# Vision tower layer on one core: keys stacked by halves, queries partly issued from ScalarE, idle products moved

**Profile.** How to read it: one execution, slowest core, us unless ns; L and a number is a source line. 1 busy time by engine, 2 the same in 40 slices (tenths; PEclk the granted TensorE clock), 3 DMA queues, 4 the chain that set the end, 5 groups by cost and what they waited for, 6 DMA issues and landing times. The chain is left out here.

```text
span 408.8 us, 7426 instructions
## 1 busy us (share of the span) xinstructions
PE 379.3 (93%) x2850; PEld 207.1 (51%) x2850; DVE 267.6 (65%) x466; ACT 216.1 (53%) x331; POOL 128.5 (31%) x109
## 2 busy tenths in 40 slices
PE   7989997889699999999999989899898999999996
PEld 7744344435278643645434434354464554664654
DVE  0025677641887979798798694367597775576571
ACT  1127423526733424777777888694756353454350
POOL 1009961000255111130353274311345162072070
PEclk9999999969999579799999999899999999999999
DMA  7980000300053581000000004645209116700101
GB/s 256 434 351 2 2 2 0 103 1 1 0 148 86 124 212 44 13 3 14 2 16 2 14 15 84 144 151 183 94 0 199 34 32 200 213 3 1 27 2 26
DMA packets 15518, 33.10 MB, mean 81 GB/s; under 512 B 7084, under 2 KB 7340, under 8 KB 14972
## 3 DMA queue, kind: packets, MB, share of 16 engines
q1 hardware_dynamic: 11592, 30.47, 24.9%
q10 hardware_dynamic: 3892, 2.17, 1.8%
HBM read 21.35 MB, written 1.18 MB: 55 GB/s over the span
## 5 line engine op out<-in xcount | busy, mean ns | idle before, releaser
L1092 DVE TENSOR_REDUCE small<-ps 128x1 f32<-128x512 f32 (+3 forms) x160 | 91.7, 631 | 18.4 <-PE ps L1481 17.6
L849 ACT ACTIVATE early<-ps 128x1024 f32<-128x1024 f32 (+3 forms) x96 | 74.3, 809 | 37.0 <-PE ps L1501 35.7
L883 ACT ACTIVATE early<-ps 128x512 f32<-128x512 f32 x96 | 56.5, 599 | 61.2 <-PE ps L1557 54.9
L1557 PE MATMUL ps<-QT,KT 64*128 64x512 f32 x384 | 70.2, 410 | 1.9 <-ACT early L883 1.9
L1481 PE MATMUL ps<-KT,QT 64*128 64x512 f32 (+3 forms) x192 | 62.0, 449 | 0.2
L1270 PE MATMUL ps<-work,params 128*128 128x512 f32 (+2 forms) x104 | 46.5, 643 | 9.2 <-DVE work L964 3.1
L1557 PEld LDWEIGHTS ps<-QT,KT 64*128 64x128 f32 x384 | 38.3, 184 | 26.8 <-issue 17.5
L1501 PE MATMUL ps<-QT,KT 64*128 64x512 f32 (+3 forms) x192 | 49.3, 414 | 1.9 <-ACT early L849 1.6
L565 POOL TENSOR_SCALAR_AFFINE_SELECT early<-early 128x512 f32<-128x512 f32 x32 | 20.5, 641 | 92.8 <-ACT early L849 92.8
L1517 PE MATMUL ps<-early 128*32 128x512 f32 (+3 forms) x384 | 44.0, 539 | 0.3 <-ACT work L820 0.3
L1217 DVE TENSOR_TENSOR work<-early,ps 128x512 f32<-128x512 f32 x48 | 31.4, 684 | 12.8 <-ACT early L883 10.2
(11 more groups left out here) (190 smaller groups left out, 596.0 us busy)
## 6 DMA issues: line engine op xcount, KB each, us to landing
early<-routing_weights SPq DMA_DIRECT2D x64, 128.0 KB, 3.2
early<-in_x SPq DMA_DIRECT2D x2, 2304.0 KB, 17.0
early<-in_x SPq DMA_DIRECT2D x2, 2048.0 KB, 13.6
QT<-high SPq DMA_DIRECT2D x16, 128.0 KB, 2.6
QT<-high SPq DMA_DIRECT2D x8, 256.0 KB, 4.8
QT<-low SPq DMA_DIRECT2D x8, 256.0 KB, 5.4
KT<-kparts SPq DMA_DIRECT2D x12, 128.0 KB, 2.8
work<-in_rope SPq DMA_DIRECT2D x2, 512.0 KB, 4.2
```

The lines of the kernel that those rows point to most:

```text
L849: act.activation(PT[:, G % 4, 2 * a:2 * a + 2, 0:w], ps[:, bank:bank + 2, 0:w], ACT.Exp, scale=float(HD) ** -0.5).then_inc(probs_ready, 1)
L883: act.activation(silu1[:, n % 4, :], ps[:, n % 3, :], ACT.Silu).then_inc(silu_ready, 1)
L1092: dve.tensor_reduce(dst, src, AX.X, ALU.max).then_inc(maxed, 1)
L1557: return pe.matmul(ps[:, bank, :], w[rows, q, i, :], cut(t[b], c)[rows], start=term == 0, stop=term == 2)
```

**Old kernel.**

| what | value |
|---|---|
| median of 3 runs | 411.1 us |
| profiled execution, its own time | 410.55 us |
| its span in the trace | 408.8 us |
| TensorE busy | 379.3 us, 93% |
| VectorE busy | 267.6 us, 65% |
| ScalarE busy | 216.1 us, 53% |
| GpSimd busy | 128.5 us, 31% |
| mean granted TensorE clock | 0.957 |

**Task.**

```python
# mixer, its end
y = y @ C_w.T
out = y * silu(res) @ out_w.T + out_b
out = out + xconv
mean = out.mean(axis=(0, 1))
var = jnp.mean((out - mean) ** 2, axis=(0, 1))
out = (out - mean) * rsqrt(var + 1e-05) * gamma + beta
# attention
h = rmsnorm(x, ln1_w)
q, k, v = h @ wq.T, h @ wk.T, h @ wv.T       # by heads
q = q * cos + rotate_half(q) * sin
k = k * cos + rotate_half(k) * sin
scores = einsum('bhtd,bhsd->bhts', q, k) / sqrt(16)
scores = where(causal, scores, -1e30)
att = softmax(scores, axis=-1)
y = einsum('bhts,bhsd->bhtd', att, v)
```

**Patch.** Five edits. The keys of sample 0 are placed by halves of the tokens: the first half as soon as its low part is there, the second under a semaphore of its own, which TensorE awaits only where a unit needs it. The second query group of sample 0 and all queries of sample 1 are issued on ScalarE's queue, between its roundings of high parts. In the mixer, `HOLD_FOR[3]` becomes 12 instead of 2. Ahead of the scores 16 idle products stand instead of 28. One such product follows each of the slots 10 to 22.

```diff
@@ -47,8 +47,9 @@
 TURNS = DUOS * DTURNS
 LATE_MOVES = (1,)
 HOLD = 8
-HOLD_FOR = (3, 6, 8, 2, 4, 6)
-VALUES_AT, HOLD_SCORES = 2, 28
+HOLD_FOR = (3, 6, 8, 12, 4, 6)
+VALUES_AT, HOLD_SCORES = 2, 16
+HOLD_SLOTS = range(10, 23)
 WARM = 12
 EARLY_UPS = (6, 2, 1)
 LAG = DTURNS + 2
@@ -284,7 +285,7 @@
         rot_high = sem("rot_high"); rot_split = sem("rot_split")
         v_ready = sem("v_ready"); v_placed = sem("v_placed"); v_blank = sem("v_blank")
         pads_blank = sem("pads_blank")
-        keys_in = [sem(f"keys_in{b}") for b in range(BATCH)]; queries_in = [sem(f"queries_in{b}") for b in range(BATCH)]; max_staged = sem("max_staged"); max_placed = [sem(f"max_placed{i}") for i in range(2)]
+        keys_far_in = sem("keys_far_in"); keys_in = [sem(f"keys_in{b}") for b in range(BATCH)]; queries_in = [sem(f"queries_in{b}") for b in range(BATCH)]; max_staged = sem("max_staged"); max_placed = [sem(f"max_placed{i}") for i in range(2)]
         scores_ready = sem("scores_ready"); maxed = sem("maxed");
         ident_ready = sem("ident_ready"); max_turned = sem("max_turned"); negmax_ready = sem("negmax_ready")
         logits_t = sem("logits_t"); probs_ready = sem("probs_ready"); pv_done = sem("pv_done"); o_out = sem("o_out")
@@ -371,8 +372,8 @@
 
             return 4 + c + 2 * late if p == 0 else 2 * c + late
 
-        def stack_queries(queue, b):
-            for a in range(HEADS // KV):
+        def stack_queries(queue, b, banks=range(HEADS // KV)):
+            for a in banks:
                 src = CHAN * (b % 2) + 32 * a
                 for kind, part in ((1, high), (2, high), (3, low)):
                     queue.dma_start(QT[kind:P:4, b, a, :].bitcast(F32),
@@ -400,18 +401,19 @@
             sp.dma_start(cos_t, rope_d[0]).then_inc(rope_in, 16)
             sp.dma_start(sin_t, rope_d[1]).then_inc(rope_in, 16)
 
-            def stack_keys(b):
+            def stack_keys(b, cols=slice(0, TOK), landed=None):
                 src = CHAN * (b // 2) + 32 * (b % 2)
                 for kind, part in ((1, khigh), (2, klow), (3, khigh)):
-                    sp.dma_start(KT[kind:P:4, b, :].bitcast(F32),
-                                 part[src:src + 32, :].bitcast(F32)).then_inc(keys_in[b], 16)
+                    sp.dma_start(KT[kind:P:4, b, cols].bitcast(F32),
+                                 part[src:src + 32, cols].bitcast(F32)).then_inc(landed or keys_in[b], 16)
 
             sp.wait_ge(pads_blank, 9)
             sp.wait_ge(rot_split, 2)
-            stack_queries(sp, 0)
+            stack_queries(sp, 0, (0,))
+            sp.wait_ge(rot_split, 3)
+            stack_keys(0, slice(0, HALF))
             sp.wait_ge(rot_split, 4)
-            stack_keys(0)
-            stack_queries(sp, 1)
+            stack_keys(0, slice(HALF, TOK), keys_far_in)
             stack_keys(1)
             def maxima_to_queries(k):
 
@@ -763,6 +765,12 @@
                 if i == 0:
                     layer_deviation(2)
                     layer_deviation(3)
+                if i == 2:
+                    act.wait_ge(pads_blank, 9)
+                    act.wait_ge(rot_split, 2)
+                    stack_queries(act, 0, (1,))
+                if i == 3:
+                    stack_queries(act, 1)
             for u in range(UNITS):
                 m = cut(mix[:, u // 2, :], u % 2)
                 act.wait_ge(centered2, u + 1)
@@ -1463,6 +1471,8 @@
                     return
                 if unit_order.index((b, i)) in first_unit:
                     pe.wait_ge(keys_in[b], 16 * 3)
+                    if b == 0 and units[i][0] >= 4:
+                        pe.wait_ge(keys_far_in, 16 * 3)
                     pe.wait_ge(queries_in[b], 16 * 3 * HEADS // KV)
                 tb, s0, ns, heads = units[i]
                 nh = len(heads)
@@ -1610,6 +1620,8 @@
                     max_slot(n)
                     if VALUES_AT <= n < VALUES_AT + 2 * UNITS:
                         values(*divmod(n - VALUES_AT, 2))
+                    if n in HOLD_SLOTS:
+                        hold_clock(4, 1)
                 elif kind == "prob":
                     prob_unit(n)
                 else:
```

**After the run.** New time over old: 1.0251, so slower.

The changed kernel took 425.91 us (median of 3 runs, 419.76 to 426.16) against 411.1 us before; the ratio is 1.0251 with a 95% interval of 1.0159 to 1.0343. A second measurement beside the kernel before, later, gave 424.21 us and a ratio of 1.0333 (1.0265 to 1.0401). All ratios compare fast executions alone, so they aren't the quotients of the medians. The change costs about 3%, where 1.2% of gain was forecast.

The account below looks back on a forecast made before the run. Bounds: half-clock TensorE behind the scan at the mixer's end, VectorE's low parts before the first maximum, VectorE's pace in the scores. Savings 2.9 + 0.4 + 1.7 = 5.0 us gave 406.1 us, range 402.8 to 410.2.

Parts of the forecast that it names:

- The mixer: End of the mixer: ten added idle products fit TensorE's 3.08 us scan wait and keep the clock up, saving 2.9 us.
- The start of the scores: Before the first maximum: TensorE free 2.8 us sooner, halved keys early enough, low parts slipping 0.7 to 0.9; 0.4 us counted.
- Thirteen products cost nothing: Score slots: the thirteen products cost TensorE 3.0 us where VectorE sets the pace, so nothing.
- The clock is held: Scores: full clock instead of 16.70 us at half saves 2.2 us, discounted to 1.7 for doubt behind slot 22.
- the opposite case: Scores: TensorE idles 2 us or more, the clock falls; 5 us plus the lost 2.2, about 414 us; chance of slower 0.07.
- The 2.2 us that the prediction hoped for: Scores: VectorE, 83% busy at half clock for 16.70 us, would fit its 13.86 us in 14.5 at full clock.

**Why the prediction was wrong.**

The main cause: one idle product was put behind each of thirteen score units (a unit is what TensorE writes into one of three PSUM banks and VectorE then takes the maximum of; the text calls its place in the order a slot). The product takes longer than the time by which VectorE was the slower engine there. With fewer idle products ahead of the scores the clock also falls before the thirteen are reached, and at half clock each costs about three times as much, 0.90 us against 0.30. With the thirteen taken out of the changed kernel it took 412.7 us instead of about 425; with the 28 products ahead restored, 414.1; with both undone, 409.9, and the stretch between the first maximum and the first probability product went from 26.9 us back to 11.5.

**The mixer: right.** The prediction said that ten more idle products fit into a wait of 3.08 us, keep the clock and save 2.9 us on six instructions; by its own row, 1.98 us for four, the six would take 3.0 and the gain be 2.8. In the trace after, the six took 3.03 us instead of 5.78, and the way from their start to the idle products ahead of the scores shrank by 3.3 us (33.2 to 29.9). Alone in the kernel before, this edit gave a ratio of 0.9934 (0.9897 to 0.9971), which is 2.7 us: nothing is seen to be given back later.

**The start of the scores: the amount right, the keys wrong.** It said that of 2.8 us taken from TensorE only about 0.4 would be kept, since VectorE's low parts (the remainders of the rounded queries and keys, which it forms before its first maximum), delayed by transfer issues on ScalarE, come first. From the start of the idle products to the first maximum the changed kernel took 6.33 us and the kernel before 6.95: 0.6 kept. The low parts did slip, by 0.57 us instead of the 0.7 to 0.9 forecast: they ended 6.41 us behind the start of the idle products instead of 5.84. ScalarE issued three transfers ahead of the fourth rounding and six more, in 4.6 us, ahead of the last two; the prediction spoke of six in all. But it also said that the halved keys land early enough, and for a TensorE that comes 2.8 us sooner they did not: it stood idle for 1.12 us until their last transfer had landed at 123.06. No maximum came later by it, since VectorE was at its low parts until 124.7.

**Thirteen products cost nothing: wrong, the step that failed.** Two errors lie in it. The price was taken from a row of 28 products back to back, 0.23 us each. Between two units a product took 0.42 us at full clock, where it stands alone; its two weight loads begin only at the product itself, with 0.19 us ahead of the first in which no weights were loaded. The Trainium skill, TensorE: Matmul & The Clock Gate, section Part 2, says that TensorE pulls a weight load ahead of running products where the row groups don't conflict or it goes to the background buffer; no run here tells why these loads weren't earlier. And the slack was taken as unlimited because VectorE sets the pace. It is a number, though: with the product in place a unit cost TensorE 0.44 us and VectorE 0.56 in a typical place, so 0.12 us were free, and 0.42 were put in. The period went from 0.56 to 0.86. With 28 products ahead, so at full clock through all these slots, the stretch grew by 4.5 us, which is 0.35 for each of the thirteen (0.42 less 0.12 is 0.30).

At half clock the same loop in the changed kernel looks like this (timeline; L1485 and L1491 are a unit's products, L1403 is the idle one, L1100 the maximum):

```profile
145.43 0.34 PE L1485 MATMUL ps<-masks 64*128 64x128 bf16 x2
...
145.58 0.67 PE L1491 MATMUL ps<-KT,QT 64*128 64x384 f32 x1
146.17 0.50 PEld L1403 LDWEIGHTS ps<-params 128*128 128x128 f32 x2 [0.33 <-issue]
146.18 0.79 PE L1403 MATMUL ps<-params 128*128 128x128 f32 x2
146.28 0.56 DVE L1100 TENSOR_REDUCE small<-ps 128x1 f32<-128x384 f32 x1 [0.92 <-PE ps L1491]
146.90 0.13 PEld L1485 LDWEIGHTS ps<-masks 64*128 64x128 bf16 x2 [0.22 <-DVE small L1100]
146.90 0.34 PE L1485 MATMUL ps<-masks 64*128 64x128 bf16 x2
```

The unit takes 0.75 us (145.43 to 146.18), the idle product 0.72 (to 146.90), and VectorE idles 0.92 of every 1.47 us. With the thirteen taken out, and the clock at half all the same, the same units look like this:

```profile
132.79 0.34 PE L1485 MATMUL ps<-masks 64*128 64x128 bf16 x2
132.95 0.67 PE L1491 MATMUL ps<-KT,QT 64*128 64x384 f32 x1
133.26 0.34 PE L1485 MATMUL ps<-masks 64*128 64x128 bf16 x2
133.41 0.67 PE L1491 MATMUL ps<-KT,QT 64*128 64x384 f32 x1
133.72 0.34 PE L1485 MATMUL ps<-masks 64*128 64x128 bf16 x2
```

Here TensorE begins a unit every 0.47 us, as the next one starts before the last one ends, and eight maxima took VectorE 4.53 us, 0.57 each: even at half clock VectorE sets the pace. So a product behind a unit costs more than its own 0.72 us; the units on its two sides no longer overlap. The period went from 0.57 to 1.47 us, 0.90 for each product and 11.7 for thirteen. Measured, the stretch took 26.9 us with them and 14.7 without, at the same early half clock: 12.2. The early half clock without them cost 3.2 us of the stretch (14.7 against 11.5), and the thirteen at full clock 4.5; about half of the 15.4 us comes only from both together.

**The clock is held: wrong, and the opposite case was underpriced.** The prediction counted 1.7 us of gain from a clock that the thirteen products hold. It also named the way it went: TensorE free too early, held by its three banks, the clock falling there, at a cost of 5 us and about 414 us in all (its terms give 406.1 + 2.2 + 5, which is 413.3). The clock did fall there, 2.9 us behind the first slot instead of 8, but the wait was only in part the one named: 1.12 us for the keys, and 0.57 behind the third unit for a bank. With 16 products ahead and none behind the slots the clock fell early too, and with 28 it didn't; whether it is the gap or the missing 2.8 us of products that matters was not separated. Alone, the early fall cost less than 5 us: 3.2 in the stretch, and 412.7 against 409.9 us in all. The size was off because that case kept the thirteen products at no cost. Without the 1.7 us of gain, and with 3.2 for the fall and the 12.2 of the thirteen, its sum would have been 423.2, near the 424.2 and 425.9 measured.

**What the held clock is worth.** With 28 ahead and the thirteen behind, the clock did stay full until 143.9 us, and the run still was slower than the one that let it fall at 130.1 (414.1 against 409.9 us). In these slots the half clock leaves little to win: in the kernel with 28 ahead and none behind the slots, VectorE was busy 6.04 of 6.70 us at half clock (130.2 to 136.9), and the stretch took 11.5 us. The 2.2 us that the prediction hoped for from VectorE's 83% busy share would have to come from farther on, up to where the products with the values run; there the time from the first probability product to the first of those went from 8.87 to 8.32 us with the thirteen in. So 0.55 us came back there, for a price of 4.5.

**What to carry to other kernels.**

Before adding idle work behind each step of a pipelined loop, compare the period of the two engines in one step, and price the added instruction standing alone between its neighbours, not from a row of its kind, and with the overlap of the neighbours that it takes away: what is free is the difference of the periods, not the other engine's busy time. Price it at half clock too, where it stands if it fails to hold the clock. And an earlier free engine is worth only what its consumer can take and its inputs allow: here the maxima came 0.6 us sooner for 2.8 us given up, TensorE waited for the keys, and the clock fell 5 us earlier behind the first slot.

**What the runs showed of the hardware.**

Idle products did not bring a fallen clock back. In the changed kernel TensorE was busy for 38.78 of 38.80 us at half clock, with the thirteen fp32 products in it, and it stayed at half through the probability products too; the clock returned 6 us after the first products with the values (160.8 us), in the second execution 4 us after them (157.7). With nothing behind the slots it had come back at 137 to 138 us, ahead of those products, and fallen again. The Trainium skill, TensorE: Matmul & The Clock Gate, section What's actually happening, describes half rate as the default from which activity of TensorE releases it; the busy share that a profile shows was here no sign of that release. What in the later products raised the clock was not tried.

How much of the first 80 us runs at half clock differs between executions with nothing changed there: none in the profile of before, 10.0 to 16.8 and 74.9 to 78.3 us in that of after, 11.3 to 14.7 in its second. The six mixer instructions behind the scan start at 83.5 and 83.8 us in the two executions that have no half clock ahead of them, at 85.4 to 85.7 in the four that have 3.4 us of it, and at 88.3 in the one that has 6.8 and 3.4. It moved the mixer's end by up to 4.6 us, so a single span could not have told the smaller of these effects.
